# The causal mask of attention in eight 32x32 tiles instead of two full products

### What is the reference?

```python
q = Q @ Wq.T + bq; k = K @ Wk.T + bk; v = V @ Wv.T + bv      # 16 heads of 8
atten = jnp.einsum('bqhd,bkhd->bhqk', q, k) / np.sqrt(HID_DIM)
mask = jnp.triu(jnp.ones((s, s), dtype=bool), k=1)
atten = jnp.where(mask, jnp.float32(-10000000000.0), atten)
out = jnp.einsum('bhqk,bkhv->bqhv', jax.nn.softmax(atten, axis=3), v)
...
x = x + jnp.tanh(g_xattn[0]) * attention(layernorm(x), ctx, ctx)
x = x + jnp.tanh(g_ffn[0]) * experts(layernorm(x))             # the best 2 of 8 for each row
```

### Which lines change?

The mask of one pair is laid by eight products in place of two. Each takes 32 rows of the identity and of a mask, and writes 32 partitions of a bank in 512 columns, with the four heads' copies of the mask read by a broadcast. The first bank's tiles take the mask rows r to r+31 for the partitions r to r+31. The second bank's take rows shifted by 32, from a second mask that is laid shifted. A semaphore increment stands ahead of the eight.

```diff
--- before.py
+++ after.py
@@ -64,7 +64,7 @@
 PAD_PRIMED = 16
 ADDED0 = 16
 SMALL = 16 * 8
-CONSTS = 12
+CONSTS = 13
 FIRST, LAST = 2, NB + 2
 PADDED_AHEAD = 2
 QSCALE = float(HD) ** -0.5
@@ -145,7 +145,8 @@
         cenT = sb("cenT", [P, P])
         ident = sb("ident", [P, P])
         ident_b = sb("ident_b", [P, P], BF16)
-        causal = sb("causal", [P, HG, P], BF16)
+        causal = sb("causal", [P, P], BF16)
+        causal_next = sb("causal_next", [P, P], BF16)
         head_mask = sb("head_mask", [P, NH])
         nth_mask = sb("nth_mask", [P, HG])
         tri8 = sb("tri8", [P, NE, NE])
@@ -233,7 +234,7 @@
         blk_in = sem("blk_in"); blk_ps = sem("blk_ps"); blkT_ok = sem("blkT_ok"); blk_lead = sem("blk_lead"); up_lead = sem("up_lead"); up_split = sem("up_split"); meta_ok = sem("meta_ok")
         slot_ok = sem("slot_ok"); wo_laid = sem("wo_laid"); up_ps = sem("up_ps"); gelu_ok = sem("gelu_ok"); down_ps = [sem(f"down_ps{k}") for k in range(PARTS)]
         y_ok = [sem(f"y_ok{k}") for k in range(PARTS)]; added = [sem(f"added{k}") for k in range(PARTS)]
-        rows_in = sem("rows_in"); pool_went = sem("pool_went"); sp_went = sem("sp_went"); meta_now = sem("meta_now")
+        rows_in = sem("rows_in"); pool_went = sem("pool_went"); pe_went = sem("pe_went"); sp_went = sem("sp_went"); meta_now = sem("meta_now")
         low_in = [sem(f"low_in{c}") for c in range(NC)]; high_in = [sem(f"high_in{c}") for c in range(NC)]; low_added = sem("low_added"); final_ok = sem("final_ok")
         dve_step = sem("dve_step"); pool_step = sem("pool_step")
 
@@ -334,6 +335,7 @@
             nc.gpsimd.memset(ident[:], 0.0).then_inc(const_z, 1)
             nc.gpsimd.memset(ident_b[:], 0.0).then_inc(const_z, 1)
             nc.gpsimd.memset(causal[:], 0.0).then_inc(const_z, 1)
+            nc.gpsimd.memset(causal_next[:], 0.0).then_inc(const_z, 1)
             nc.gpsimd.memset(head_mask[:], 1.0).then_inc(const_z, 1)
             nc.gpsimd.memset(tri8[:], 1.0).then_inc(const_z, 1)
             nc.gpsimd.memset(before[:], 1.0).then_inc(const_z, 1)
@@ -346,7 +348,7 @@
             nc.gpsimd.iota(ids[:], pattern=[[P, PARTS]], base=2 * ROWS, channel_multiplier=1).then_inc(const_ok, 1)
             nc.gpsimd.iota(room_at[:], pattern=[[ROOM, NE]], base=0, channel_multiplier=0,
                            allow_small_or_imprecise_dtypes=True).then_inc(const_ok, 1)
-            pool.wait_ge(const_z, 7)
+            pool.wait_ge(const_z, 8)
             nc.gpsimd.affine_select(out=before[:], in_=before[:], compare_op=ALU.is_gt, fill=0.0, base=0,
                                     pattern=[[1, P]], channel_multiplier=-1).then_inc(const_ok, 1)
             nc.gpsimd.iota(pad_rec[:, :, ID_AT:ID_AT + 1], pattern=[[2 * P, PARTS], [0, 1]], base=2 * ROWS,
@@ -356,7 +358,14 @@
                                         pattern=[[-1, P]], channel_multiplier=1).then_inc(const_ok, 1)
 
             nc.gpsimd.affine_select(out=causal[:], in_=causal[:], compare_op=ALU.is_ge, fill=MASKED, base=0,
-                                    pattern=[[0, HG], [-1, P]], channel_multiplier=1).then_inc(const_ok, 1)
+                                    pattern=[[-1, P]], channel_multiplier=1).then_inc(const_ok, 1)
+            nc.gpsimd.affine_select(out=causal_next[:], in_=causal_next[:], compare_op=ALU.is_ge, fill=MASKED, base=-32,
+                                    pattern=[[-1, P]], channel_multiplier=1).then_inc(const_z, 1)
+            pool.wait_ge(const_z, 9)
+            nc.gpsimd.memset(causal_next[0:32], 0.0).then_inc(const_z, 1)
+            pool.wait_ge(const_z, 10)
+            nc.gpsimd.affine_select(out=causal_next[0:32], in_=causal_next[0:32], compare_op=ALU.is_ge, fill=MASKED, base=P - 32,
+                                    pattern=[[-1, P]], channel_multiplier=1).then_inc(const_ok, 1)
 
             nc.gpsimd.affine_select(out=head_mask[:], in_=head_mask[:], compare_op=ALU.is_ge, fill=0.0, base=0,
                                     pattern=[[-HD, NH]], channel_multiplier=1).then_inc(pool_step, 1)
@@ -1019,13 +1028,17 @@
                 if not first:
                     pe.wait_ge(exp_ok, NG * (b - 1) + g + 2)
                 pair = (g, g + 1)
-                for h in pair:
-                    mm(bank[h][:], ident_b[:], causal[:].rearrange("p h k -> p (h k)"), start=True, stop=False)
+                pe.sem_inc(pe_went, 1)
+                for r in range(0, P, 32):
+                    for h, mask in zip(pair, (causal, causal_next)):
+                        t = (r + 32 * (h - g)) % P
+                        mm(bank[h][r:r + 32, :], ident_b[t:t + 32, t:t + 32], mask[t:t + 32].unsqueeze(1).to_broadcast([32, HG, P]),
+                           start=True, stop=False, skip_group_check=True)
                 for q_part, k_part in ((LEAD, LEAD), (REST, LEAD), (LEAD, REST)):
                     for h in pair:
                         rows = slice(32 * h, 32 * h + 32)
                         m = mm(bank[h][:], Qx[rows, p, q_part, 0], Kx[rows, p, k_part].rearrange("p h k -> p (h k)"),
-                               start=False, stop=(k_part == REST))
+                               start=False, stop=(k_part == REST), skip_group_check=True)
                         if k_part == REST:
                             m.then_inc(s_ps, 1)
```

### Where does the old version spend its time?

One profiled execution on the slowest core, in us unless ns is written; L12 is line 12 of the kernel. 1 busy time (PEld: TensorE's weight loads), 2 busy tenths in 40 slices (PEclk: granted clock), 3 DMA queues, 4 the chain that ended last, 5 costly groups with the idle time before them and its releaser, 6 DMA issues.

```text
span 475.0 us, 14133 instructions
## 1 busy us (share of the span) xinstructions
PE 420.3 (88%) x4464; PEld 328.3 (69%) x4502; DVE 329.6 (69%) x1136; ACT 309.1 (65%) x890; POOL 260.0 (55%) x314
## 2 busy tenths in 40 slices
PE   2988699999999999999999999585999999999940
PEld 2555366666666666666666676474999999999940
DVE  3798547687879888798898889582556655554547
ACT  1677788898989898988988898381344344334310
POOL 5346924334348558384683772775565556455540
PEclk9999799999999999999999999987999999999985
DMA  4338400000000000010000000122433333332299
GB/s 128 109 113 244 156 1 1 3 2 1 3 14 24 12 19 30 1 36 12 18 31 0 30 20 14 55 68 82 123 93 94 84 98 95 92 89 80 75 310 273
DMA packets 43141, 32.44 MB, mean 68 GB/s; under 512 B 4465, under 2 KB 38770, under 8 KB 43106
## 3 DMA queue, kind: packets, MB, share of 16 engines
q1 hardware_dynamic: 34306, 20.20, 15.5%
q0 software_dynamic: 4576, 9.71, 6.0%
q10 hardware_dynamic: 4224, 2.10, 1.5%
HBM read 18.50 MB, written 13.50 MB: 67 GB/s over the span
## 4 chain that ended last, share of the span: by engine, by line
PE 76%; DVE 9%; ACT 5%; issue 4%; DMA 3%; SPq 1%; POOL 0%; DVEq 0%; ACTq 0%; POOLq 0%
PE bank L1049 13%; PE bank L1176 13%; PE bank L1027 12%; PE bank L1037 12%; PE bank L1167 11%; PE bank L1023 5%; ACT probs L535 3%; PE bank L1152 2%; PE bank L1057 2%; PE bank L1064 1%; DMA KT<-halves 1%; DVE rows_sb L648 1%; DMA halves<-probs,ids 1%; DVE nmax L686 1%; DVE x_all L957 1%
## 5 line engine op out<-in xcount | busy, mean ns | idle before, releaser
L535 ACT ACTIVATE probs<-bank,nmax 128x128 f32<-128x128 f32 x512 | 144.2, 397 | 22.8 <-DVE nmax L686 22.8
L686 DVE TENSOR_REDUCE nmax<-bank 128x4 f32<-128x512 f32 x128 | 83.0, 687 | 38.8 <-PE bank L1027 36.2
L479 POOL DMA_INDIRECT halves<-probs,ids x75 | 72.6, 968 | 60.3 <-DVE probs L949 42.0
L616 ACT ACTIVATE rows_sb<-bank 128x384 f32<-128x384 f32 x100 | 49.2, 492 | 84.7 <-PE bank L1167 82.1
L414 POOL DMA_INDIRECT records<-record,places x64 | 63.8, 997 | 48.4 <-DVE places L813 32.4
L558 ACT COPY probsT<-bank 128x512 f32<-128x512 f32 x128 | 75.8, 619 | 8.6 <-PE bank L1037 7.0
L1176 PE MATMUL bank<-KT,rows_sb 128*128 128x128 f32 x600 | 71.1, 275 | 0.0
L1037 PE MATMUL bank<-ident,probs 128*128 128x128 f32 x512 | 71.0, 282 | 0.0
L1176 PEld LDWEIGHTS bank<-KT,rows_sb 128*128 128x128 f32 x600 | 69.0, 192 | 0.0
L1037 PEld LDWEIGHTS bank<-ident,probs 128*128 128x128 f32 x512 | 55.8, 142 | 18.2 <-issue 17.5
L1027 PE MATMUL bank<-Kx,Qx 32*128 32x512 f32 x384 | 62.5, 429 | 0.9
(11 more groups left out here) (165 smaller groups left out, 642.4 us busy)
## 6 DMA issues: line engine op xcount, KB each, us to landing
w_raw<-records SPq DMA_DIRECT2D x26, 207.0 KB
x_all<-in_x SPq DMA_DIRECT2D x8, 256.0 KB, 2.9
rows_sb<-in_ctx SPq DMA_DIRECT2D x8, 256.0 KB, 3.1
down_raw<-in_L_ffn_expert_down SPq DMA_DIRECT2D x1, 2048.0 KB, 15.6
QT<-halves SPq DMA_DIRECT2D x8, 256.0 KB, 5.1
KT<-halves SPq DMA_DIRECT2D x8, 256.0 KB, 4.7
out<-x_all ACTq DMA_DIRECT2D x8, 256.0 KB, 3.7
records<-pad_rec SPq DMA_DIRECT2D x8, 207.0 KB, 3.0
```

Source lines behind the costliest of these rows:

```text
L479: nc.gpsimd.indirect_dma_start(halves[:, :], bass.IndirectOffsetOnAxis(ids[:, part:part + 1].bitcast(U32), 0), y[:, part, :], None).then_i ...
L535: e = nc.scalar.activation(probs[:, p, h], bank[g][:, (h - HG * g) * P:(h - HG * g + 1) * P], ACT.Exp, bias=nmax[:, p, h:h + 1])
L686: nc.vector.tensor_reduce(nmax[:, p, HG * g:HG * g + HG], bank[g][:].rearrange("p (h k) -> p h k", h=HG), AX.X, ALU.max, negate=True).then ...
```

### How long did it take before?

| | before |
|---|---|
| median of 3 runs | 475.34 us (474.52 to 478.64) |
| profiled execution: own time, span | 476.82 us, 475.0 us |
| busy, TensorE matmul | 420.3 us (88%) |
| busy, TensorE weight load | 328.3 us (69%) |
| busy, VectorE | 329.6 us (69%) |
| busy, ScalarE | 309.1 us (65%) |
| busy, GpSimd | 260.0 us (55%) |

### What did the forecast say?

The prediction took TensorE to bound attention. Of at most 14 us from the masks it expected 0.08 us net from each of 64 pairs, 5 us, giving 470 us, with 459 to 484 as the range.

### Faster or slower?

Change in run time: -1.7%.

| | before | after |
|---|---|---|
| median | 475.29 us (4 runs, 474.52 to 478.64) | 468.17 us (4 runs, 467.67 to 468.84) |
| ratio, 95% interval | | 0.9834 [0.98, 0.9868] |
| profiled execution: own time, span | 476.82 us, 475.0 us | 467.67 us, 465.9 us |
| first to last start of a mask's weight load | 50.1 to 292.8 us | 49.4 to 283.4 us |

The kernel became 7.1 us, or 1.7%, faster. In the two profiled executions the stretch in which masks are laid went from 242.7 to 234.0 us, 8.7 of the 9.1 us between the spans.

The account below looks back on a forecast made before the run.

Parts of the forecast that it names:

- TensorE sets the pace of attention, and ScalarE has room: Attention, 190 to 230 us: TensorE busy 39.01 of 40 us, ScalarE 35.30; ScalarE, 88% busy, can still go faster.
- At best one pass in place of two, 0.21 us a pair: Mask products: eight tiles streaming at once halve a pair's 0.43 us; over 64 pairs 14 us would go.
- The pace of the tiles: Mask tiles: at 32 ns apiece no gain; at about half, 16 ns, the pair ends at 0.33 us.
- What stands against the gain: Ahead of every mask pair: one more semaphore instruction, beside an issue gap of 0.16 us already there.
- Smaller weight loads help: Mask tiles: weight loads smaller than the 98 ns for each 128x128 help the gain; no separate size given.
- The way to a slower kernel: Mask tiles sharing 32 rows or columns run in turn: four runs of two cost 0.43 us more a pair, 502 us.
- Two runs of four cost nothing extra: Mask tiles: if those sharing rows or columns run as two successive sets of four, no time is added.
- The sum: All 64 mask pairs: 0.08 us net from each, 5 us in total, giving 470 us.

### Why the prediction came out near, and where its sum was off

The cause of the gain: the eight 32x32 tiles lie in eight different cells of the array and stream their 512 columns at the same time, so that the mask of a pair (the banks of two groups of heads) costs one pass where two full products cost two. From the mask's start to the scores it is 0.34 us after and 0.53 to 0.54 us before. With the 32-row shift of the second bank's tiles taken out, so that two tiles at a time share a cell, it is 0.54 us again and the kernel took 479.94 us; with the shift, in the same order of instructions, it took 468.10 us.

- **TensorE sets the pace of attention, and ScalarE has room.** This held for most steps (a step is one block of attention). From 190 to 230 us TensorE is busy 39.94 of 40 us after the change, ScalarE 36.71, and the median step fell by 0.293 us, the sum of what its two pairs gained (0.200 and 0.093 us). It did not hold for all. Twelve of the 29 steps with masks fell by 0.22 us in the mean; in one of them TensorE waits 0.22 us for ScalarE's copy of the probabilities. The two steps without a mask at the end took 0.6 us longer. So 1.5 us of the 8.5 us that 29 steps would gain were lost; what limits each of these steps was not tested.
- **At best one pass in place of two, 0.21 us a pair.** This is the right mechanism: 0.200 us is what the pair behind the value products (probabilities times values) gains.
- **The pace of the tiles.** This step was mis-sized. The value products, four tiles side by side, come every 32 ns, and the prediction took about half of that, 16 ns, for the mask's tiles, so that the eighth would start 0.11 us late. But 32 ns is an average over tiles that wait for their cells. In the trace four value products start 7 ns apart, and the next four, in the same cells, 109 ns after the first. The eight mask tiles, all in different cells, start 3 to 4 ns apart, 0.02 us in all. The Trainium skill gives such a pace in "TensorE: Matmul & The Clock Gate", Part 3, "Measured speedup vs the span model": a packed group takes one product's time and about 4 ns for each further tile. The trace agrees (223.71 to 223.74 us for eight).
- **What stands against the gain.** The prediction named a semaphore increment ahead of each pair, beside an issue gap of 0.16 us. Neither is a cost. The increment alone, in the kernel before, gave 474.93 us against 475.63 (ratio 0.9996 [0.9965, 1.0026]). The gap was no gap: before, the trace has two mask weight loads there and one product, so a product's record is missing where the engine seems idle. What does stand against the gain is a later start behind the transpose of the centred rows, which the first pair of each step follows. There the full products began 0.164 us after the transpose, and the tiles begin 0.258 us after it, with or without the shift. This takes 0.09 of the 0.19 us in the 29 pairs that follow such a transpose, 2.7 us.
- **Why they start later there** is not settled by a run of its own. The traces show where the time goes: the full products' weight load begins 1 to 2 ns after the transpose and runs beside it, the tiles' load begins about 256 ns after it. The increment is not the reason, as in 24 of 29 such pairs it had run before the transpose began. What fits is the shape: behind the 128x32 value products the mask's weight load begins 0.33 us after the last eight of them in either kernel. The Trainium skill states a rule of this kind in "TensorEngine Tiling (Array Packing)", "Key Properties": a change of the tiling mode drains the engine. By that rule the change adds one drain in each step, behind the transpose, and none behind the value products; the trace agrees, with 0.09 us more in the one place and none in the other.
- **Smaller weight loads help.** They do not show: one load takes 87 ns for 98, and the unshifted tiles, with the same small loads, were 4.3 us slower than full products.
- **The way to a slower kernel.** The tiles that share rows or columns do not run one after another; those that share a cell do. "Two runs of four cost nothing extra" was nearly so: the unshifted tiles are two runs of four, and cost 0.9% [0.6%, 1.2%] more than before. In their trace the later start behind the transpose makes most of the first pair's 0.11 us (0.80 for 0.69 us to the scores), and the second pair takes the same 0.87 us.
- **The sum.** 0.08 us net from each of 64 pairs was 5 us and 470 us. Measured were 7.1 us, 0.11 us a pair, and 468.17 us. That it came so near is partly luck, as its errors worked against each other: the pace of the tiles was taken too slow, while the drag was laid on the wrong instruction and not on the first pairs, and the 1.5 us lost in the longer and last steps were not in it.

### What carries over to other kernels?

A product whose operand is sparse in blocks (an identity, a mask) can be cut to the cells that do work, and it gains if what would have been a second full product can lie in other cells: here the shift paid (468.10 us with it, 479.94 us without), not the smaller tiles. Before an engine's idle time is taken as a gap, count the records on both its queues: a missing record looks like a wait. A pace averaged over tiles that wait for the same cells (32 ns here) tells how fast the cells come free, not how fast tiles in free cells start (3 to 4 ns).

### What did the runs show of the hardware?

- Eight tiles that use each 32-row strip and each 32-column strip twice, for two banks, start 3 to 4 ns apart and stream together; in turn between the banks or bank by bank makes no difference (468.17 and 468.10 us). When two tiles share each cell, the second four start 0.22 us after the first four (479.94 us).
- The start of a product depends on the shape of the tile ahead: 0.16 us from a 128x128 transpose to a 128x128 product, whose weights load beside the transpose, 0.26 us to 32x32 tiles, whose weights do not. Behind the last eight 128x32 value products the weight load of either begins after 0.33 us.
- A semaphore increment on TensorE's queue ahead of every pair costs nothing that can be measured here (0.9996 [0.9965, 1.0026]).
